# All transposes of a projection stage made by the DMA crossbar, SBUF to SBUF, instead of by TensorE

## The chip, the cores and the metric

One Trainium2 chip, all 8 cores, one launch. Each core takes half of the query rows of one of the four sequences and all of that sequence's keys and values, so the cores do the same work and don't wait for each other. The metric is the device time of the slowest core, in microseconds.

## The reference

A layer of attention and a feed-forward layer, each between two layernorms, with residuals:

```python
x = x + layernorm(attention(layernorm(x), Wqkv, Wout))     # x: 4 x 4096 x 2048
x = x + layernorm(ffn(layernorm(x), w1, w3, w2))
# attention: 16 heads of 128, qkv = x @ Wqkv.T, rotary embedding on q and k,
#            causal softmax(q k^T / sqrt(128)) v, then @ Wout.T
# ffn: w1, w3, w2 quantised to (-1, 0, 1) * mean|w|; silu(x w1^T) * (x w3^T) w2^T, hidden 5461
```

## The kernel before

Each engine has its own program, written out by one Python function in one order; waits are semaphore counts placed by hand (`b.w(engine, semaphore, count)`). Nothing reorders the instructions of an engine. The change lies in the projection stage, the first third of the program. The later stages (scores, output projection, feed-forward) are not touched.

The stage has three parts: Q (16 blocks of 128 rows), K (32) and V (32). At the start of each, the part's weights (2048 x 2048, bf16, `wsb`) are loaded on POOL's queue. Each block of rows `tb` goes through these steps; buffers are double, by the parity `par` of the block:

- `p1_loads`: SP loads the rows of x (1 MB, `xin`), and for Q and K the cosine and sine rows, whose buffers are free after the rotary step of the block two before.
- `p1_stage_ln`: layernorm. Sum on VectorE (L258), square sum on ScalarE (L260), small steps on both, and the normalised rows in bf16, `xnb` (L288). It is emitted for block tb + 1 between the two halves of block tb.
- `p1_stage_tp`: TensorE transposes `xnb` in 16 pieces of 128x128 into PSUM (L299), VectorE copies them to `xhT` (L306) in two copies. It is emitted for block tb + 1 at the end of block tb.
- Two halves `dh` of 1024 output columns: 32 matmuls each (L372, L376) into `pa`. For Q and K VectorE does the rotary step (L390, L396 twice, L400) into `qks`; for V ScalarE copies the result (L407).
- For Q and K, after both halves, TensorE transposes `qks` (L420, 8 pieces for each half), VectorE copies to `fmstg` (L428), and ScalarE's queue stores it in four DMAs to `qsp` or `ksp`. V is stored as it is, in one DMA.
- `emit_spass_tiles(2)`: two strips of w1, w3 or w2 (139 in all) are loaded by SP into two buffers; ScalarE sums their absolute values (L218), and POOL adds that to a total (L228). SP loads a strip when ScalarE is through with the one two before.

All DMAs are issued from one helper line (L133), and all waits from L128. SP's program has the loads of x, cosines and sines, and the strips, in the order above.

Of the kernel before, what the change touches and what calls it, by code (L numbers as in the profile page):

```python
# [11 lines left out]
BF16 = mybir.dt.bfloat16  # L12
# [32 lines left out]
def _r(ap, pattern, **kw):  # L45
    return ap.rearrange(pattern, **kw)
# [47 lines left out]
class Bld:  # L94
# [35 lines left out]
    def dma(self, qeng, sem, out, in_):  # L130
# [2 lines left out]
            inst = self.engobj.dma_start(out=out, in_=in_)  # L133
        return self.sig(inst, sem, 16)

    def barrier(self, state):
        for sem in ["ld", "st"] + [f"d{i}" for i in range(8)] + [f"s{i}" for i in range(4)]:
            self.w("sync", sem, self.cnt[sem])
        for sem in ["sd", "act"] + [f"s{i}" for i in range(4)]:
            self.w("scalar", sem, self.cnt[sem])  # L140
        self.w("gpsimd", "gd", self.cnt["gd"])
        self.w("gpsimd", "gq", self.cnt["gq"])
        self.w("vector", "dve", self.cnt["dve"])
        self.w("tensor", "pe", self.cnt["pe"])
        for e in ENGS:
            inst = self.engobj.nop() if self.eng == e else None
            self.sig(inst, "ph", 1)
        tgt = self.cnt["ph"]
        self.engobj.wait_ge(self.sems["ph"], tgt)
# [3 lines left out]
def emit_program(b, t):  # L153
# [3 lines left out]
    pa, pb = t["pa"], t["pb"]  # L157
# [7 lines left out]
    i = b.V.memset(t["ones_f"][:], 1.0)  # L165
# [10 lines left out]
    xnb = [bf.take(2048), bf.take(2048)]  # L176
    xhT = [bf.take(2048), bf.take(2048)]
# [61 lines left out]
    pe_ptfree = {}  # L239
# [10 lines left out]
    xnb_cons = {}  # L250
    xhT_mm = {}

    PT = [pb[:, 0:512].bitcast(BF16), pb[:, 512:1024].bitcast(BF16)]

    def ln_normalize(xsrc, dst_bf, par, rows=128):
        sb = ln_ring[par % 2]
        c_sq_prev = None
# [32 lines left out]
        return b.sig(i, "dve")  # L290

    def xhat_transposes(par):
        b.w("vector", "pe", xhT_mm.get(par, 0))
        for g in range(2):
            b.w("tensor", "dve", pe_ptfree.get(g, 0))
            last = None
            for j8 in range(8):
                j = g * 8 + j8
                i = b.T.transpose(PT[g][:, j8 * 128:(j8 + 1) * 128],  # L299
                                  xnb[par][:, j * 128:(j + 1) * 128],  # L300
                                  t["identsb"][:])
                if i is not None:
                    last = i
            c = b.sig(last, "pe")
            b.w("vector", "pe", c)
            i = b.V.tensor_copy(xhT[par][:, g * 1024:(g + 1) * 1024], PT[g][:])  # L306
            pe_ptfree[g] = b.sig(i, "dve")
        xhT_done[par] = b.cnt["dve"]

    parts = [("q", 0, NB_Q), ("k", 2048, NB_K), ("v", 4096, NB_K)]  # L310
    for pidx, (part, poff, nblk) in enumerate(parts):
# [30 lines left out]
        def p1_stage_ln(tb):  # L342
            par = tb % 2
            b.w("vector", f"d{par}", xld_map[tb])
            b.w("scalar", f"d{par}", xld_map[tb])
            b.w("vector", "pe", xnb_cons.get(par, 0))
            cnorm = ln_normalize(xin[par][:], xnb[par][:], tb)
            xin_free[par] = (cnorm, b.cnt["act"])
            cnorm_map[tb] = cnorm

        def p1_stage_tp(tb):
            par = tb % 2
            b.w("tensor", "dve", cnorm_map[tb])
            xhat_transposes(par)
            xnb_cons[par] = b.cnt["pe"]

        p1_loads(0)
        p1_stage_ln(0)
# [1 line left out]
        for tb in range(nblk):  # L360
            par = tb % 2
            if tb + 1 < nblk:
                p1_loads(tb + 1)
            c_cs = ccs_map.get(par, 0)
            for dh in range(2):
                b.w("tensor", "act", vevac_done.get((dh,), 0))
                b.w("tensor", "dve", rope_done.get(("t1", dh), 0))
                b.w("tensor", "gd", wld)
                b.w("tensor", "dve", xhT_done[par])
                last = None  # L370
                for ec in range(16):
                    i = b.T.matmul(pa[:, dh * 1024: dh * 1024 + 512],  # L372
                                   xhT[par][:, ec * 128:(ec + 1) * 128],
                                   wsb3[:, ec, dh * 1024: dh * 1024 + 512],
                                   start=(ec == 0), stop=(ec == 15))
                    i2 = b.T.matmul(pa[:, dh * 1024 + 512: dh * 1024 + 1024],  # L376
                                    xhT[par][:, ec * 128:(ec + 1) * 128],
                                    wsb3[:, ec, dh * 1024 + 512: dh * 1024 + 1024],
                                    start=(ec == 0), stop=(ec == 15))
                    last = i2 if i2 is not None else i  # L380
                c_mm = b.sig(last, "pe")
                mm_done[(par, dh)] = c_mm
                paH = pa[:, dh * 1024:(dh + 1) * 1024]
                if part in ("q", "k"):
                    b.w("vector", "pe", c_mm)
                    b.w("vector", f"d{2 + par}", c_cs)
                    pa3 = _r(paH, "p (h d) -> p h d", h=8)
                    t13 = _r(t1f[dh][:], "p (h d) -> p h d", h=8)
                    cosb = bcast_mid(ctile[par][:], 8)
                    i = b.V.tensor_tensor(t13, pa3, cosb, ALU.mult)  # L390
                    b.sig(i, "dve")
                    for hf in range(2):
                        ov = half_view(t2f[dh][:], 8, hf)
                        iv = half_view(paH, 8, 1 - hf)
                        sv = half_bcast(stile[par][:], 8, hf)
                        i = b.V.tensor_tensor(ov, iv, sv, ALU.mult)  # L396
                        b.sig(i, "dve")
                    b.w("vector", "dve", b.cnt["dve"])
                    b.w("vector", "pe", qks_free.get(dh, 0))
                    i = b.V.tensor_add(qks[dh][:], t1f[dh][:], t2f[dh][:])  # L400
                    c = b.sig(i, "dve")
                    rope_done[("t1", dh)] = c
                    rope_done[(par, dh)] = c
                else:
                    b.w("scalar", "pe", c_mm)
                    b.w("scalar", f"s{2 + par}", vstg_free.get(par, 0))
                    i = b.A.activation(vstg[par][:, dh * 1024:(dh + 1) * 1024],  # L407
                                       paH, AF.Copy)
                    vevac_done[(dh,)] = b.sig(i, "act")
                if dh == 0 and tb + 1 < nblk:  # L410
                    p1_stage_ln(tb + 1)
            xhT_mm[par] = b.cnt["pe"]
            if part in ("q", "k"):
                for dh in range(2):
                    b.w("tensor", "dve", rope_done[(par, dh)])
                    b.w("tensor", f"s{par}", fmstg_free.get(par, 0))
                    b.w("tensor", "dve", pe_ptfree.get(dh, 0))
                    last = None
                    for j in range(8):
                        i = b.T.transpose(PT[dh][:, j * 128:(j + 1) * 128],  # L420
                                          qks[dh][:, j * 128:(j + 1) * 128],
                                          t["identsb"][:])
                        if i is not None:
                            last = i
                    cpe = b.sig(last, "pe")
                    qks_free[dh] = cpe
                    b.w("vector", "pe", cpe)
                    i = b.V.tensor_copy(  # L428
                        fmstg[par][:, dh * 1024:(dh + 1) * 1024], PT[dh][:])
                    pe_ptfree[dh] = b.sig(i, "dve")  # L430
                sp = t["qsp"] if part == "q" else t["ksp"]
                b.w("scalar", "dve", b.cnt["dve"])
                dst = _r(sp, "(h d) T -> d h T", d=128)[:, :, tb * 128:(tb + 1) * 128]
                srcv = _r(fmstg[par][:], "p (h d) -> p h d", h=16)
                fmstg_free[par] = dma3(b, "scalar", f"s{par}", dst, srcv, 4)
            else:
                b.w("scalar", "act", b.cnt["act"])
                vstg_free[par] = b.dma("scalar", f"s{2 + par}",
                                       t["vsp"][tb * 128:(tb + 1) * 128, :],
                                       vstg[par][:])  # L440
            if tb + 1 < nblk:
                p1_stage_tp(tb + 1)
            emit_spass_tiles(2)
# [627 lines left out]
def build_program():  # L1071
# [33 lines left out]
    with ExitStack() as ctx:  # L1105
# [10 lines left out]
        t["pa"] = En(nc.psum_tensor("pa", [128, 2048], F32))  # L1116
        t["pb"] = En(nc.psum_tensor("pb", [128, 2048], F32))
        sem_names = (["ld", "gd", "sd", "st", "pe", "dve", "act", "gq", "ph"]
                     + [f"d{i}" for i in range(8)] + [f"s{i}" for i in range(4)])
        sems = {n: En(nc.semaphore(n)) for n in sem_names}  # L1120
        for val, idx in t["consts"].items():
            nc.const_aps.register(F32, val, t["cpool"][:, idx:idx + 1])
# [116 lines left out]
```

How the kernel before makes its waits and increments, by code:

```python
    def sig(self, inst, sem, n=1):  # L117
        self.cnt[sem] += n
        if inst is not None:
            inst.then_inc(self.sems[sem], n)
        return self.cnt[sem]
# [1 line left out]
    def w(self, eng, sem, val):  # L123
        if val <= 0:
            return
        assert val <= self.cnt[sem], (sem, val, self.cnt[sem])
        if self.eng == eng:
            self.engobj.wait_ge(self.sems[sem], val)
# [7 lines left out]
    def barrier(self, state):  # L136
        for sem in ["ld", "st"] + [f"d{i}" for i in range(8)] + [f"s{i}" for i in range(4)]:
            self.w("sync", sem, self.cnt[sem])
        for sem in ["sd", "act"] + [f"s{i}" for i in range(4)]:
            self.w("scalar", sem, self.cnt[sem])
        self.w("gpsimd", "gd", self.cnt["gd"])
        self.w("gpsimd", "gq", self.cnt["gq"])
        self.w("vector", "dve", self.cnt["dve"])
        self.w("tensor", "pe", self.cnt["pe"])
        for e in ENGS:
            inst = self.engobj.nop() if self.eng == e else None
            self.sig(inst, "ph", 1)
        tgt = self.cnt["ph"]
        self.engobj.wait_ge(self.sems["ph"], tgt)
```

## Time and profile before

| | |
|---|---|
| median of 3 runs | 6899.23 us (6884.95 to 7127.08) |
| span of the profiled execution, slowest core | 6884.1 us |
| spans of the other cores | 6859.1 to 6884.0 us |
| mean granted TensorE clock, slowest core | 0.834 |
| TensorE busy | 4857.2 us, 71% |
| VectorE busy | 2250.7 us, 33% |
| ScalarE busy | 1417.3 us, 21% |

The table's busy shares are means over stages with different limits; the parts of the projection stage are shown apart below. The profile gives the span of its execution, from the first to the last instruction; it lies 0.85 us under the lowest of the runs. A granted clock of 1.00 is 2.4 GHz, the level below it 1.2 GHz.

### The profile page before, as it was taken

Reading aid. Unit: us, or ns where it says so; the run is one execution under the profiler, and the core shown is the slowest. Engines: PE = TensorE matmul, PEld = TensorE weight load, DVE = VectorE, ACT = ScalarE, POOL = GpSimd, SP = SyncE. Lnnn points to the kernel's source line nnn. Section 1 sums busy time; section 2 is a strip of 40 time slices with the busy share of each in tenths; the row PEclk is TensorE's granted clock in tenths of the full one; section 3 lists DMA queues with packets and bytes.
Section 4 is the critical chain, followed back from the end, with each engine's and each line's share of the span. In section 5 each row is a group of like instructions: output and inputs, shape, how many; then the busy total and the mean of one; then the engine's idle time right before and its main releaser. Section 6 shows DMA issues by size and latency. Waiting matters only on the chain.

```text
span 6884.1 us, 58985 instructions; the slowest of 8 cores (6859.1 to 6884.1 us)
## 1 busy us (share of the span) xinstructions
PE 4857.2 (71%) x20684; PEld 1972.0 (29%) x20684; DVE 2250.7 (33%) x2417; ACT 1417.3 (21%) x1543; POOL 56.5 (1%) x175
## 2 busy tenths in 40 slices
PE   4765777759954455566579983554999999786566
PEld 2332333324420011111112221222444444333233
DVE  3544555523336655544432222332000000010122
ACT  1221222235311122233345540111000000000000
POOL 0000000000000000000000000000000000000000
PEclk9877888879976677777789996777999999898788
DMA  6455444466445545544433215333222222345544
GB/s 144 134 148 122 145 133 137 144 177 235 154 144 184 188 161 172 183 154 154 170 121 80 72 34 120 92 92 107 56 56 64 56 55 55 110 135 168 170 149 147
DMA packets 763499, 881.28 MB, mean 128 GB/s; under 512 B 538368, under 2 KB 629972, under 8 KB 715302
## 3 DMA queue, kind: packets, MB, share of 16 engines
q1 hardware_dynamic: 552540, 678.95, 31.7%
q10 hardware_dynamic: 177396, 165.01, 7.1%
q0 software_dynamic: 33280, 33.56, 3.4%
q8 instruction: 177, 2.90, 0.2%
q14 instruction: 106, 0.87, 0.1%
HBM read 729.18 MB, written 181.75 MB: 132 GB/s over the span
## 4 chain that ended last, share of the span: by engine, by line
PE 61%; DVE 17%; DMA 7%; issue 7%; ACT 5%; another core or an unknown queue 2%; SPq 1%; ACTq 1%; DVEq 0%; POOL 0%; POOLq 0%
PE pa L882 9%; PE pb L899 9%; PE pa L372 7%; PE pa L376 6%; PE pb L631 5%; PE pb L627 5%; PE pa L589 4%; PE pa L985 4%; PE pb L985 4%; ACT BFA L601 3%; DVE BFA L528 3%; PE pb L749 2%; PE pa L749 2%; PE pb L660 2%; DVE FAA L390 2%
## 5 line engine op out<-in xcount | busy, mean ns | idle before, releaser
L372 PE MATMUL pa<-BFA 128*128 128x512 bf16 x2560 | 1018.2, 398 | 251.6 <-DMA BFA<-wqkvT 173.5
L627 PE MATMUL pb<-BFA 128*128 128x512 bf16 x1280 | 551.0, 430 | 705.6 <-ACT BFA L601 454.6
L376 PE MATMUL pa<-BFA 128*128 128x512 bf16 x2560 | 1014.5, 396 | 0.0
L601 ACT ACTIVATE BFA<-pa,biascsb 128x1024 bf16<-128x1024 f32 x640 | 705.1, 1112 | 1442.6 <-DVE BFA L528 683.5
L882 PE MATMUL pa<-BFA 128*128 128x512 bf16 (+1 forms) x2752 | 603.0, 380 | 36.7 <-DMA BFA<-r3sp 36.7
L899 PE MATMUL pb<-BFA 128*128 128x512 bf16 (+1 forms) x2752 | 601.0, 379 | 0.0
L985 PE MATMUL pa<-BFA 128*128 128x512 bf16 (+1 forms) x1376 | 365.2, 389 | 259.8 <-DMA BFA<-w2rsp 239.2
L631 PE MATMUL pb<-BFA,ones_b 128*1 128x512 bf16 x1280 | 533.7, 417 | 0.0
L909 DVE SCALAR_TENSOR_TENSOR BFA<-pb,stats,BFA 128x2048 bf16<-128x2048 f32 (+1 forms) x43 | 101.1, 2351 | 1127.9 <-PE pb L899 1127.9
L611 DVE TENSOR_TENSOR BFA<-BFA 128x512 bf16<-128x512 bf16 x512 | 195.2, 422 | 837.1 <-ACT BFA L601 837.0
L589 PE MATMUL pa<-BFA 128*128 128x512 bf16 x1280 | 424.1, 425 | 20.3 <-DMA BFA<-vsp 20.3
L627 PEld LDWEIGHTS pb<-BFA 128*128 128x128 bf16 x1280 | 127.4, 100 | 1085.2 <-issue 1079.9
L372 PEld LDWEIGHTS pa<-BFA 128*128 128x128 bf16 x2560 | 260.0, 102 | 591.9 <-issue 322.4
L882 PEld LDWEIGHTS pa<-BFA 128*128 128x128 bf16 (+1 forms) x2752 | 271.3, 99 | 361.4 <-issue 39.7
L899 PEld LDWEIGHTS pb<-BFA 128*128 128x128 bf16 (+1 forms) x2752 | 270.4, 98 | 323.6
L985 PE MATMUL pb<-BFA 128*128 128x512 bf16 (+1 forms) x1376 | 360.4, 385 | 0.0
L218 ACT ACTIVATE BFA<-FAA 128x2048 bf16<-128x2048 f32 (+1 forms) x139 | 247.3, 1779 | 531.3 <-DVE BFA L306 436.8
L376 PEld LDWEIGHTS pa<-BFA 128*128 128x128 bf16 x2560 | 259.0, 101 | 320.3 <-issue 47.9
L528 DVE SCALAR_TENSOR_TENSOR BFA<-FAA,stats 128x2048 bf16<-128x2048 f32 (+1 forms) x139 | 304.2, 2189 | 14.9 <-DVE FAA L523 0.5
L890 ACT ACTIVATE BFA<-pa,stats 128x2048 bf16<-128x2048 f32 (+1 forms) x43 | 84.6, 1967 | 1076.5 <-PE pa L882 1076.5
L390 DVE TENSOR_TENSOR FAA<-pa,FAA 128x1024 f32<-128x1024 f32 x96 | 117.3, 1221 | 553.8 <-PE pa L376 553.8
L420 PE MATMUL pb<-identsb,BFA 128*128 128x128 bf16 x768 | 77.9, 263 | 279.7 <-DVE BFA L400 279.7
(83 smaller groups left out, 3368.9 us busy)
## 6 DMA issues: line engine op xcount, KB each, us to landing
FAA<-w2T SPq DMA_DIRECT2D x84, 1024.0 KB, 7.1
BFA<-w2rsp SPq DMA_DIRECT2D x336, 256.0 KB, 2.6
FAA<-w1T SPq DMA_DIRECT2D x64, 1024.0 KB, 8.9
FAA<-x_tok SPq DMA_DIRECT2D x64, 1024.0 KB, 8.5
FAA<-w3T SPq DMA_DIRECT2D x64, 1024.0 KB, 9.7
BFA<-vsp SPq DMA_DIRECT2D x160, 256.0 KB, 8.0
FAA<-x_own SPq DMA_DIRECT2D x32, 1024.0 KB, 9.2
BFA<-wqkvT POOLq DMA_DIRECT2D x24, 1024.0 KB, 38.4
```

What stands on the lines that cost most here:

```text
L372: i = b.T.matmul(pa[:, dh * 1024: dh * 1024 + 512], xhT[par][:, ec * 128:(ec + 1) * 128], wsb3[:, ec, dh * 1024: dh * 1024 + 512], start=( ...
L376: i2 = b.T.matmul(pa[:, dh * 1024 + 512: dh * 1024 + 1024], xhT[par][:, ec * 128:(ec + 1) * 128], wsb3[:, ec, dh * 1024 + 512: dh * 1024 + ...
L390: i = b.V.tensor_tensor(t13, pa3, cosb, ALU.mult)
L528: i = b.V.scalar_tensor_tensor(rstg[slot][0:rows, 0:fw], qtl[slot][0:rows, 0:fw], stats[0:rows, thb + 1:thb + 2], sqscr2[slot][0:rows, 0:f ...
L589: i = b.T.matmul(pa[:, (2 * pr + kt % 2) * 512:(2 * pr + kt % 2 + 1) * 512], kwin[ring][:, kt * 128:(kt + 1) * 128], qwin[ring][:], start= ...
L601: i = b.A.activation(ptv, pa[:, pr * 1024:(pr + 1) * 1024], AF.Exp, bias=bc2, scale=SCL)
L627: i = b.T.matmul(ovb, vwin[ring][:, kt * 128:(kt + 1) * 128], PTr[ptr][:], start=(kt == 0), stop=(kt == KT - 1))
L631: i = b.T.matmul(lq[0:1, :], t["ones_b"][:], PTr[ptr][:], start=(kt == 0), stop=(kt == KT - 1))
L749: i = b.T.matmul(X[:, o0:o0 + 512], attT[par][:, ec * 128:(ec + 1) * 128], wosb3[:, ec, o0:o0 + 512], start=(ec == 0), stop=(ec == 15))
L882: i = b.T.matmul(pa[0:hw, tq * 512:(tq + 1) * 512], r13[:, ec, :], x2T3[:, ec, tq * 512:(tq + 1) * 512], start=(ec == 0), stop=(ec == 15))
L899: i = b.T.matmul(pb[0:hw, tq * 512:(tq + 1) * 512], r33[:, ec, :], x2T3[:, ec, tq * 512:(tq + 1) * 512], start=(ec == 0), stop=(ec == 15))
L985: i = b.T.matmul(PS[tb][:, f2 * 512:(f2 + 1) * 512], lhs, w2s[ring][0:hw, f2 * 512:(f2 + 1) * 512], start=(hc == 0), stop=(hc == NHC - 1))
```

## The change

A helper `dma_t` issues a transposing DMA from SP. The 16 transposes and two copies per block of `xnb` become one DMA of 128x2048 from `xnb` to `xhT`, with a semaphore for each parity (t0, t1). The transposes and copies of `qks` become one DMA of 128x1024 for each half from `qks` to `fmstg`, with a semaphore for each half (u0, u1). PSUM and the identity matrix are no longer used for this. The waits move with the work: SP waits for the rotary step, for the spill that frees `fmstg`, for the layernorm and for the matmuls that free `xhT`; TensorE waits for t, ScalarE for u0 and u1 before the spill, VectorE for t before it overwrites `xnb` and for u before it overwrites `qks`. SP's program now has, per block of Q or K: the loads of x, cosines and sines, u0, u1, t, and the strips.

```diff
 
+    def dma_t(self, sem, out, in_):
+        inst = None
+        if self.eng == "sync":
+            inst = self.engobj.dma_start_transpose(out=out, in_=in_)
+        return self.sig(inst, sem, 16)
+
     def barrier(self, state):
-        for sem in ["ld", "st"] + [f"d{i}" for i in range(8)] + [f"s{i}" for i in range(4)]:
+        for sem in ["ld", "st"] + [f"d{i}" for i in range(8)] + [f"s{i}" for i in range(4)] + ["t0", "t1", "u0", "u1"]:
             self.w("sync", sem, self.cnt[sem])
...
     xhT_mm = {}
-
-    PT = [pb[:, 0:512].bitcast(BF16), pb[:, 512:1024].bitcast(BF16)]
 
...
     def xhat_transposes(par):
-        b.w("vector", "pe", xhT_mm.get(par, 0))
-        for g in range(2):
-            b.w("tensor", "dve", pe_ptfree.get(g, 0))
-            last = None
-            for j8 in range(8):
-                j = g * 8 + j8
-                i = b.T.transpose(PT[g][:, j8 * 128:(j8 + 1) * 128],
-                                  xnb[par][:, j * 128:(j + 1) * 128],
-                                  t["identsb"][:])
-                if i is not None:
-                    last = i
-            c = b.sig(last, "pe")
-            b.w("vector", "pe", c)
-            i = b.V.tensor_copy(xhT[par][:, g * 1024:(g + 1) * 1024], PT[g][:])
-            pe_ptfree[g] = b.sig(i, "dve")
-        xhT_done[par] = b.cnt["dve"]
+        b.w("sync", "pe", xhT_mm.get(par, 0))
+        xhT_done[par] = b.dma_t(f"t{par}", _r(xhT[par][:], "p (c t) -> p c t", c=16),
+                                xnb[par][:])
 
...
             b.w("scalar", f"d{par}", xld_map[tb])
-            b.w("vector", "pe", xnb_cons.get(par, 0))
+            b.w("vector", f"t{par}", xnb_cons.get(par, 0))
             cnorm = ln_normalize(xin[par][:], xnb[par][:], tb)
...
             par = tb % 2
-            b.w("tensor", "dve", cnorm_map[tb])
+            b.w("sync", "dve", cnorm_map[tb])
             xhat_transposes(par)
-            xnb_cons[par] = b.cnt["pe"]
+            xnb_cons[par] = xhT_done[par]
 
...
                 b.w("tensor", "gd", wld)
-                b.w("tensor", "dve", xhT_done[par])
+                b.w("tensor", f"t{par}", xhT_done[par])
                 last = None
...
                     b.w("vector", "dve", b.cnt["dve"])
-                    b.w("vector", "pe", qks_free.get(dh, 0))
+                    b.w("vector", f"u{dh}", qks_free.get(dh, 0))
                     i = b.V.tensor_add(qks[dh][:], t1f[dh][:], t2f[dh][:])
...
                 for dh in range(2):
-                    b.w("tensor", "dve", rope_done[(par, dh)])
-                    b.w("tensor", f"s{par}", fmstg_free.get(par, 0))
-                    b.w("tensor", "dve", pe_ptfree.get(dh, 0))
-                    last = None
-                    for j in range(8):
-                        i = b.T.transpose(PT[dh][:, j * 128:(j + 1) * 128],
-                                          qks[dh][:, j * 128:(j + 1) * 128],
-                                          t["identsb"][:])
-                        if i is not None:
-                            last = i
-                    cpe = b.sig(last, "pe")
-                    qks_free[dh] = cpe
-                    b.w("vector", "pe", cpe)
-                    i = b.V.tensor_copy(
-                        fmstg[par][:, dh * 1024:(dh + 1) * 1024], PT[dh][:])
-                    pe_ptfree[dh] = b.sig(i, "dve")
+                    b.w("sync", "dve", rope_done[(par, dh)])
+                    b.w("sync", f"s{par}", fmstg_free.get(par, 0))
+                    qks_free[dh] = b.dma_t(
+                        f"u{dh}",
+                        _r(fmstg[par][:, dh * 1024:(dh + 1) * 1024],
+                           "p (h t) -> p h t", h=8), qks[dh][:])
                 sp = t["qsp"] if part == "q" else t["ksp"]
-                b.w("scalar", "dve", b.cnt["dve"])
+                for dh in range(2):
+                    b.w("scalar", f"u{dh}", qks_free[dh])
                 dst = _r(sp, "(h d) T -> d h T", d=128)[:, :, tb * 128:(tb + 1) * 128]
...
         sem_names = (["ld", "gd", "sd", "st", "pe", "dve", "act", "gq", "ph"]
-                     + [f"d{i}" for i in range(8)] + [f"s{i}" for i in range(4)])
+                     + [f"d{i}" for i in range(8)] + [f"s{i}" for i in range(4)]
+                     + ["t0", "t1", "u0", "u1"])
         sems = {n: En(nc.semaphore(n)) for n in sem_names}
```

## Rows read from the trace of the kernel before

**Rows 1.** Busy time, clock and DMA of the parts Q, K and V.

```profile
78.00:500.00 422.00, 300.78 (x1536) 151.64 (x1536) 222.80 (x272) 95.16 (x128) 12.41 (x39) 0.83 0.45 133
553.00:1391.00 838.00, 603.64 (x3056) 302.94 (x3056) 443.10 (x538) 186.15 (x251) 12.16 (x64) 0.82 0.42 134
1452.00:1965.00 513.00, 476.78 (x2548) 228.92 (x2548) 163.83 (x216) 222.94 (x275) 8.16 (x43) 1.00 0.46 175
```

**Rows 2.** Chain that ended last, two K blocks: start us, us, what.

```profile
607.36 1.24 DVE BFA L400
608.95 1.01 PE pb L420 x8
609.96 0.85 PE pb L299 x8
612.02 0.70 DVE BFA L306
612.86 0.38 PE pa L372
...
620.10 1.23 DVE FAA L390
...
631.58 1.24 DVE BFA L400
...
637.08 0.58 PE pa L372
...
647.10 1.23 DVE FAA L390
```

**Rows 3.** The same columns as rows 1, over one block's matmuls each.

```profile
612.86:626.70 13.84, 13.84 (x65) 6.29 (x66) 6.14 (x7) 5.33 (x6) 0.38 (x2) 1.00 0.69 250
637.08:653.00 15.92, 15.92 (x61) 6.62 (x62) 5.72 (x5) 5.90 (x6) 0.38 (x2) 0.82 0.60 195
```

**Rows 4.** Timeline of VectorE: rotary steps after the short idle time, first and last.

```profile
138.86 1.22 DVE L390 TENSOR_TENSOR FAA<-pa,FAA 128x1024 f32<-128x1024 f32 x1 [7.39 <-PE pa L376]
...
1343.78 1.22 DVE L390 TENSOR_TENSOR FAA<-pa,FAA 128x1024 f32<-128x1024 f32 x1 [7.39 <-PE pa L376]
```

**Rows 5.** Timeline of all engines, two V blocks.

```profile
1613.16 0.38 PE L372 MATMUL pa<-BFA 128*128 128x512 bf16 x1 [1.10 <-DVE BFA L306]
...
1621.30 1.90 ACT L260 ACTIVATE BFA<-FAA 128x2048 bf16<-128x2048 f32 x1
...
1625.47 1.35 DVE L288 TENSOR_SCALAR BFA<-FAA,stats 128x2048 bf16<-128x2048 f32 x1 [0.97 <-ACT stats L284]
...
1629.22 0.38 PE L372 MATMUL pa<-BFA 128*128 128x512 bf16 x1 [1.10 <-DVE BFA L306]
...
1640.89 1.35 DVE L288 TENSOR_SCALAR BFA<-FAA,stats 128x2048 bf16<-128x2048 f32 x1 [0.70 <-ACT stats L284]
```

**Rows 6.** Timeline of SP's queue: a K block, then a V block.

```profile
617.51 0.33 SPq L133 DMA_DIRECT2D FAA<-x_tok  x1
...
1614.98 2.75 SPq L133 DMA_DIRECT2D FAA<-w2T  x2
1617.89 0.33 SPq L133 DMA_DIRECT2D FAA<-x_tok  x1
```

**Rows 7.** DMA issues of the whole span: KB each, median us to landing.

```profile
FAA<-x_tok SPq DMA_DIRECT2D x64, 1024.0 KB, 8.5
...
BFA<-wqkvT POOLq DMA_DIRECT2D x24, 1024.0 KB, 38.4
...
ksp<-BFA ACTq DMA_DIRECT2D x128, 128.0 KB, 2.6
vsp<-BFA ACTq DMA_DIRECT2D x32, 512.0 KB, 2.7
```

**Rows 8.** Timeline of ScalarE's queue: one K spill.

```profile
610.84 2.09 ACTq L133 DMA_DIRECT2D ksp<-BFA  x4
```

**Rows 9.** DMA issues, columns as rows 7, from 500 to 1300 us.

```profile
BFA<-wqkvT POOLq DMA_DIRECT2D x2, 1024.0 KB, 29.3
```

## The prediction

> **What bounds the kernel now.** I read the granted clock and busy time by part first, because the change touches only the first third of the span: Q (16 row blocks, 422 us), K (32, 838 us) and V (32, 513 us) [rows 1]. TensorE is busy 71 to 72% of Q and K at a mean clock of 0.82 to 0.83, but 93% of V at 1.00. So one block of K and one of V must be costed separately.
>
> The chain of waits shows a K block [rows 2]. The rotary step of the second half ends at 608.60. Then come 1.01 us of Q/K transposes, from 609.96 the transposes of the next block's normalised rows in two groups, a 0.70 us copy, and the next projection matmul starts at 612.86: 4.26 us after the rotary step. It takes 7.24 us to the rotary step of the first half (620.10), and from there VectorE alone carries the chain: rotary, layernorm of the next block, rotary, 12.7 us to 632.82. VectorE, not the matmuls of the second half, is late there. A second kind of block differs in one piece: its first half takes 10.02 us (637.08 to 647.10). The granted clock is 1.00 over the matmuls of the first block and 0.82 over those of the second [rows 3], so the second begins at the lower of the two levels, 1.2 instead of 2.4 GHz, after TensorE stood mostly idle since the end of its matmuls. Of the 46 blocks of Q and K that follow another in their part, 20 wait the short time (7.39 us) and 26 the long one (about 10.1) [rows 4].
>
> In V there is no rotary step. A block takes 16.06 us (1613.16 to 1629.22), all at full clock. The layernorm of the next block waits on ScalarE for the evacuation of the first half: Square begins at 1621.30, and the normalised rows are ready at 1626.82 and 1642.24, that is 13.66 and 13.02 us after the block's first matmul (mean 13.3), only just ahead of the transposes [rows 5].
>
> Last, the DMA queue of SP. The strips of w1, w3 and w2 and the next x block are issued in one run behind each other: in V, x starts 2.91 us after the first strip [rows 6]. These loads are now a whole block ahead: the x block issued at 617.51 is normalised only after 647.10 [rows 2, 6].
>
> **The change part by part.** Removed per Q or K block: 16 + 16 transposes and four VectorE copies; per V block 16 and two. In their place SP issues, per Q or K block, a transpose of 128x1024 for each half (u0, u1) and one of 128x2048 (t), and per V block one t. The removed work is all inside the 4.26 us and the V gap; nothing else on TensorE or VectorE gets shorter, because VectorE's copies stand in those gaps too. The chain becomes: rotary ends, SP issues u1, then t (whose input was ready long before, but which stands behind u1 in SP's program), t lands, matmul. u0 is issued when the rotary step of the first half ends, beside the second half's matmuls, and costs nothing as long as it and the loads ahead of it are through before u1.
>
> The trace has no crossbar transpose, so it must be bounded. Low end: a plain store of 512 KB in one DMA lands in 2.7 us [rows 7] and one issue costs 0.33 us [rows 6]. Then u1 and t land 3.4 us after the first issue (two issues and 2.7). Near end: the K spill moves the same 512 KB in 256-byte runs; its four DMAs take 2.09 us to issue [rows 8] and the last lands 2.6 us later [rows 7]. That prices t at 4.7 us and the pair at 1.05 + 2.1 + 2.6 = 5.75. Far end: the slowest transfer in the trace, the projection weights, takes 38.4 us per MB at the median [rows 7], 19.2 us per 512 KB; the pair is then 28.8 us (768 KB). I take the near row, since a transpose also touches 256-byte pieces, with its issue doubled: the spill has such short runs on one side only (its SBUF side is 1 KB long), a transpose cuts both. That is 2.1 us of issue for u, 4.2 for t, 2.6 to land: pair 8.9 us, t alone 6.8.
>
> Q and K: 8.9, and 0.2 for two semaphores (0.35 passes between the rotary step and the transpose that waits for it [rows 2]), against 4.26 is +4.84 us per block, x46 = +223 us. TensorE now stands idle longer before each block, without its transposes, so I let all blocks start at the lower level: 20 blocks x 2.78 us (10.02 minus 7.24) = +56.
>
> V has two loops. By TensorE: 13.3 us to the normalised rows, then t, 6.8, and 0.2: 20.3 against 16.06, +4.3. By SP: its program has t before the strips and the next x, so SP no longer runs ahead; they are issued only when t has been. From one t to the next: 4.2 issue of t, 2.91 to the issue of x, 8.5 to its landing [rows 7], 1.9 Square, 3.3 to the normalised rows (3.62 in that block, 0.64 less in the other [rows 5]), 0.1: 20.9, +4.8. The strips (139, two a block) last into V's 22nd block, so 21 blocks go by the second and 10 by the first: 101 + 43 = +144. Behind SP's waits in Q and K stand the same loads, but 12.7 us of VectorE work cover them there; if that cover failed, the layernorm would wait for x as in V. ScalarE waits for u0 and u1 before the spill, and queued behind that are two strip sums and the next Square, which VectorE needs only after the next block's first half (10.02 us) and its rotary step: nothing, at this price.
>
> Sum: 223 + 56 + 144 = +423 us. The profiled execution spans 6884.1 us, beside a lowest run of 6884.95 and a median of 6899.23, 0.2% above; added to the median, 7322 us. The first t of each part is hidden in the wait for the part's weights (38.4 us a MB [rows 7]): nothing.
>
> **Rivals.** (1) The crossbar runs as plain copies do. At the low end the pair costs 3.6 with semaphores against 4.26: -0.7 x 46 = -32; V by SP 0.33 + 16.6 + 0.1 = 17.0, +1.0 x 21, by TensorE +0.1 x 10: +22. In all -10: 6889 us, no change. This is the case on the other side. It decides at a pair of 4.1 us in Q and K. For it: the source is SBUF, and bursts of loads show the queue not full on average [rows 1]. Against it: the nearest row with short runs is already 5.75. The Trainium skill, "Advanced Engine Details and Errata", X-Bar Transpose (TRN2), says that transposes run about as fast as regular DMAs, which is this rival; no run here shows it yet.
>
> (2) The pieces are made one by one, and the transposes become the bound of Q, K and V. At the price of the K part's own weights, 29.3 us per MB [rows 9], the pair is 22.0 us: +17.9 x 46 = 825; clock 56; V 13.5 + 14.65 = 28.15, +12.1 x 31 = 375; and V's blocks lose the full clock at their start, 2.78 x 31 = 86: +1342, 8241 us. At the far end: (29.0 - 4.26) x 46 = 1138, 56, (13.5 + 19.2 - 16.06) x 31 = 516, 86: +1796, 8695. For it: every short run of a transpose must be scattered over 128 partitions, which no row does. Against it: the slow row is a load that another queue's software issues into a full engine set. The Trainium skill, "VectorE: DVE Perf Modes", The three transpose paths, gives 1309 ns for one 128x128 by the crossbar and 390 on TensorE; sixteen of them in a row would be 20.9 us for t, an estimate, and the sum by it 8870. The trace has TensorE at 8 such transposes in 0.85 us [rows 2], 0.11 each in a row, faster than that page's figure.
>
> (3) The doubled issue is too much and the near price holds: 1.69 x 46 = 78, clock 56, V +2.7 x 21 and +2.1 x 10 = 78: +212, 7111 us. I count it with the forecast, as its lower half.
>
> **How the numbers follow.** Forecast with (3), 7040 to 7700: 0.60. Rival 1, within 2% (138 us; about what a measurement can tell from no change): 0.17. Rival 2, above 7700: 0.21. Faster by over 2%: 0.02, since even a free pair (-4.06 x 46 = -187) would leave V bound by its loads. So slower 0.81. The range takes in most of rival 1 and the 29.3 us per MB of rival 2, 6930 to 8300, and leaves out some 0.17: the fastest part of rival 1 and the far end.
>
> **What would show it.** Right: DMA issues of SP of about 2 and 4 us; 9 us from the rotary step to the next matmul in K; V blocks of 20 to 21 us with the x load on the chain; every K block's first half taking 10 us. Wrong: a pair under 4.1 us (rival 1), or u0 still in the queue when u1 is issued, and K blocks over 40 us (rival 2). An effect outside the first 1965 us would have no step here at all.

## The result and the profile after

The changed kernel takes 7214.92 us at the median of five runs, the kernel before 6899.23 at the median of its five. Runs in which one die kept a lower clock than the other are left out of all comparisons here, and where an experiment had no other run, the spans of the other die's four cores are given. That leaves three runs of each, 7199.89 to 7214.92 us (median 7209.37) against 6884.95 to 6899.23 (median 6895.81): +314 us, a ratio of 1.0456 with a 95% interval of 1.0437 to 1.0475. The profiled execution spans 7213.4 us, 329.3 more than the 6884.1 of before.

Nearly all of it lies in the projection stage. The parts on the slowest cores, measured in VectorE's timeline from the first rotary step of a part to its last (V: from the second block's normalised rows to the last block's, 30 steps):

| | Q | K | V, 30 blocks |
|---|---|---|---|
| before | 392.0 us | 808.8 us | 479.6 us |
| after | 442.1 | 906.7 | 656.4 |
| difference | +50.1 | +97.9 | +176.8 |

Q's first rotary step comes 9.4 us sooner (at 78.7 us instead of 88.0), and the pauses between the parts are some 3 us longer. So at the last normalised rows of V the changed kernel is 318.7 us behind. The other 10.6 come later, where the eight cores of one kernel differ by 20 us (before) or 33 us (after) anyway. V, with half as many transposes per block as Q and K, loses most. The windows of the changed kernel (columns as in [rows 1]; K, then V with strips, then V without) show the granted clock at 0.77 in K, where it was 0.82, and at 0.84 to 0.85 in V, where it was 1.00 [rows 1]:

```profile
605.00:1525.00 920.00, 510.31 (x2042) 212.82 (x2040) 356.51 (x411) 184.90 (x246) 11.78 (x62) 0.77 0.56 155
1620.00:2100.00 480.00, 350.43 (x1392) 145.79 (x1390) 91.50 (x110) 179.39 (x218) 8.18 (x43) 0.84 0.60 185
2100.00:2280.00 180.00, 139.21 (x550) 57.83 (x551) 33.27 (x40) 35.71 (x49) 0.00 (x0) 0.85 0.36 100
```

The chain of waits over a K block, which answers to [rows 2]: start, length, what. The matmuls are L363 now, the rotary step L381 to L391.

```profile
708.07 1.24 DVE BFA L391
...
709.41 1.22 SPq L139
...
710.78 4.88 DMA BFA<-BFA
...
715.80 0.58 PE pa L363
...
725.74 1.22 DVE FAA L381
...
738.55 1.22 SPq L139
...
739.92 4.91 DMA BFA<-BFA
...
744.96 0.59 PE pa L363
...
753.98 1.22 DVE FAA L381
```

The rotary step ends at 709.31 and the next block's matmuls begin at 715.80: 6.49 us instead of 4.26. Over the 46 blocks of Q and K on this core the mean is 6.91, against 4.28 on the core profiled before. SP issues u1 for 1.22 us, then t, which lands 4.88 us after its issue begins. The first halves take 9.94 and 9.02 us, both at the lower clock level at first (matmuls of 0.58 and 0.59 us); in the kernel before, 7.24 and 10.02 us took turns [rows 2]. All 46 blocks begin at the lower level now, and their first halves take 9.38 us on the mean, against 8.80. VectorE's piece between them is the same 12.7 us.

V with strips goes by another chain. In it stands the issue of t, but neither t's flight nor TensorE:

```profile
1764.61 3.30 SPq L139
1768.01 1.13 SPq L133
1769.24 0.38 SPq L133
1769.77 11.25 DMA FAA<-x_tok
1781.53 2.30 DVE stats L262
...
1785.71 1.36 DVE BFA L292
1787.19 1.86 SPq L139
```

SP spends 3.30 us on t, then issues two strips and x; x lands 11.25 us later, the layernorm follows, and only then can the next t be issued: 22.58 us from t to t. The 20 blocks with strips in the table's 30 take 22.1 us each on the mean of the eight cores, against 16.0. The timeline at the first matmul of a V block with strips and of one without, with the issue of its t (idle time and releaser in brackets):

```profile
1770.82 0.59 PE L363 MATMUL pa<-BFA 128*128 128x512 bf16 x1 [7.21 <-DMA BFA<-BFA]
1771.19 0.63 PE L367 MATMUL pa<-BFA 128*128 128x512 bf16 x1
...
1771.62 0.63 PE L363 MATMUL pa<-BFA 128*128 128x512 bf16 x1
...
2203.01 2.17 SPq L139 DMA_TRANSPOSE BFA<-BFA  x1
...
2208.19 0.59 PE L363 MATMUL pa<-BFA 128*128 128x512 bf16 x1 [4.36 <-DMA BFA<-BFA]
```

TensorE stood 7.21 or 4.36 us (4.2 to 8.1 over all of V on this core), and both blocks begin with matmuls 0.43 us apart, at the lower level. In the kernel before it stood 1.10 [rows 5], and the clock was 1.00 throughout [rows 1]. The DMA issues (KB each, median us to landing), which answer to [rows 7], and the transposes of V with strips alone (duration of the issue in ns, minimum, median, maximum; then the landing):

```profile
FAA<-x_tok SPq DMA_DIRECT2D x64, 1024.0 KB, 10.9
...
BFA<-wqkvT POOLq DMA_DIRECT2D x24, 1024.0 KB, 33.4
...
ksp<-BFA ACTq DMA_DIRECT2D x128, 128.0 KB, 11.1
vsp<-BFA ACTq DMA_DIRECT2D x32, 512.0 KB, 4.6
...
BFA<-BFA SPq DMA_TRANSPOSE x176, 3.3
```

```profile
L139 SPq DMA_TRANSPOSE BFA<-BFA x22: 1360/2028/4092, 1632.1 to 2099.6; - x22
...
DMA to landing us min/median/max: 4.9/5.9/7.5
```

x lands 10.9 us after its issue instead of 8.5, and the K spill, on ScalarE's queue, 11.1 instead of 2.6. The weights land sooner, after 33.4 instead of 38.4 [rows 7], which fits Q's earlier start; why they do was not tried.

### The profile page after: what moved, and what is told of

Same layout as the page of the kernel before. It is cut to its first block, busy times and chain, and to the rows that moved or that the text cites. A ratio compares the mean times of both kernels' runs of the same rounds, so it can differ in the third digit from the quotient of the medians.

```text
span 7213.4 us, 54367 instructions; the slowest of 8 cores (7151.8 to 7213.4 us)
## 1 busy us (share of the span) xinstructions
PE 4767.1 (66%) x18636; PEld 1822.4 (25%) x18636; DVE 2083.1 (29%) x2161; ACT 1420.2 (20%) x1543; POOL 57.6 (1%) x175
## 3 DMA queue, kind: packets, MB, share of 16 engines
q1 hardware_dynamic: 820316, 746.08, 36.3%
## 4 chain that ended last, share of the span: by engine, by line
PE 51%; DVE 16%; DMA 15%; issue 7%; ACT 5%; SPq 3%; another core or an unknown queue 1%; ACTq 1%; DVEq 0%; POOL 0%; POOLq 0%
PE pa L864 8%; PE pb L881 8%; PE pb L613 5%; PE pb L609 4%; PE pa L571 4%; DMA BFA<-BFA 4%; PE pa L967 4%; PE pb L967 4%; PE pa L363 4%; PE pa L367 4%; ACT BFA L583 3%; DVE BFA L510 3%; DMA FAA<-x_tok 3%; DVE stats L262 2%; SPq L133 2%
## 5 line engine op out<-in xcount | busy, mean ns | idle before, releaser
L363 PE MATMUL pa<-BFA 128*128 128x512 bf16 x2560 | 1078.5, 421 | 992.2 <-DMA BFA<-BFA 765.4
L367 PE MATMUL pa<-BFA 128*128 128x512 bf16 x2560 | 1072.0, 419 | 0.0
L363 PEld LDWEIGHTS pa<-BFA 128*128 128x128 bf16 x2560 | 272.4, 106 | 1391.7 <-issue 1154.7
L571 PE MATMUL pa<-BFA 128*128 128x512 bf16 x1280 | 423.0, 424 | 17.8 <-DMA BFA<-vsp 17.8
L381 DVE TENSOR_TENSOR FAA<-pa,FAA 128x1024 f32<-128x1024 f32 x96 | 117.2, 1221 | 883.7 <-PE pa L367 883.7
L367 PEld LDWEIGHTS pa<-BFA 128*128 128x128 bf16 x2560 | 270.8, 106 | 356.1 <-issue 113.9
L262 DVE TENSOR_REDUCE stats<-FAA 128x1 f32<-128x2048 f32 x80 | 182.5, 2281 | 524.2 <-DMA FAA<-x_tok 515.2
## 6 DMA issues: line engine op xcount, KB each, us to landing
FAA<-x_tok SPq DMA_DIRECT2D x64, 1024.0 KB, 10.9
BFA<-wqkvT POOLq DMA_DIRECT2D x24, 1024.0 KB, 33.4
```

The lines of the kernel that those rows point to most:

```text
L262: i = b.V.reduce_sum(stats[:, sb + 0:sb + 1], xsrc, axis=AX.X)
L363: i = b.T.matmul(pa[:, dh * 1024: dh * 1024 + 512], xhT[par][:, ec * 128:(ec + 1) * 128], wsb3[:, ec, dh * 1024: dh * 1024 + 512], start=( ...
L367: i2 = b.T.matmul(pa[:, dh * 1024 + 512: dh * 1024 + 1024], xhT[par][:, ec * 128:(ec + 1) * 128], wsb3[:, ec, dh * 1024 + 512: dh * 1024 + ...
L571: i = b.T.matmul(pa[:, (2 * pr + kt % 2) * 512:(2 * pr + kt % 2 + 1) * 512], kwin[ring][:, kt * 128:(kt + 1) * 128], qwin[ring][:], start= ...
```

## The experiments

My theory after the trace: the crossbar transpose is cheap, and the loss comes from where it stands. In Q and K, t waits in SP's program behind u1, and TensorE waits for t; in V, the loads wait in SP's program behind t. The rivals: the transposes' own traffic slows everything beside it; and the clock, which fell because TensorE no longer has its transposes. Each kernel below is the changed kernel with one edit, or, where it says so, the kernel before with one. They ran in three later jobs, without the changed kernel beside them. The kernel before took 6885 to 6977 us over the four jobs, so totals of two jobs that lie less than that apart say little, and small effects are read from the parts of the traces.

**t before u1.**

```diff
                 for dh in range(2):
+                    if dh == 1 and tb + 1 < nblk:
+                        p1_stage_tp(tb + 1)
                     b.w("sync", "dve", rope_done[(par, dh)])
...
-            if tb + 1 < nblk:
+            if tb + 1 < nblk and part == "v":
                 p1_stage_tp(tb + 1)
```

> In Q and K, SP issues t before u1 instead of behind it; V as in the changed kernel. Theory of the queue order (t stands behind a wait for the rotary step that it does not need): t's input is ready 3.7 us before the rotary step ends, t needs some 5 us from issue to landing, so a K block's gap from the rotary step to the next matmul falls from 6.5 to about 1.6 us: 4.9 x 46 = 225 us less than the changed kernel, about 6990. Rival, the crossbar's traffic itself slows the blocks (more packets beside the same loads): the packets are the same, so no more than 50 us less, above 7165.

Measured: 6948, 6961 and 6961 us, 249 us under the changed kernel's 7209. The K part takes 735.8 us on the slowest core, less than before the change (808.8), with as many packets as in the changed kernel. The timeline shows why; L292 ends the layernorm, L421 the rotary step:

```profile
907.20 1.35 DVE L292 TENSOR_SCALAR BFA<-FAA,stats 128x2048 bf16<-128x2048 f32 x1 [0.70 <-ACT stats L288]
...
908.67 4.94 SPq L139 DMA_TRANSPOSE BFA<-BFA  x2
...
911.05 1.22 DVE L421 TENSOR_TENSOR BFA<-FAA 128x1024 bf16<-128x1024 f32 x1 [0.17 <-DVE FAA L417]
...
913.14 0.58 PE L393 MATMUL pa<-BFA 128*128 128x512 bf16 x1 [8.60 <-DMA BFA<-BFA]
...
921.68 1.23 DVE L411 TENSOR_TENSOR FAA<-pa,FAA 128x1024 f32<-128x1024 f32 x1 [9.40 <-PE pa L397]
```

The chain of the same stretch gives t's flight:

```profile
908.67 4.33 DMA BFA<-BFA
```

t is issued 0.1 us after the layernorm and lands at 913.00, 0.7 us after the rotary step (912.27). The matmul follows 0.87 us after that step, where it was 4.26 [rows 2] and then 6.49. Most of the transpose now lies beside VectorE's work. The place in the queue was the cost in Q and K; the traffic rival is out there. The clock did not come back with the shorter wait: all first halves still begin at the lower level (8.54 us in this block, 9.73 on the core's mean).

**V's transposes back on TensorE.** `xhat_transposes` of the kernel before is used where `part` is V.

```diff
-            b.w("sync", "dve", cnorm_map[tb])
-            xhat_transposes(par)
+            if part in ("q", "k"):
+                b.w("sync", "dve", cnorm_map[tb])
+                xhat_dma(par)          # as in the change
+            else:
+                b.w("tensor", "dve", cnorm_map[tb])
+                xhat_pe(par)           # as in the kernel before
```

> Only V's 31 transposes of the normalised rows go back to TensorE (and V's first); Q and K as in the changed kernel. If Q and K cost 139 us and V about 185, as the lengths of the parts in the two traces say, this is 185 below the changed kernel, about 7030. If V's loss came from something that Q and K leave behind (state of the queues, late strips), V stays above 20 us a block and the time stays above 7150.

Measured: 7024 to 7039 us, median 7026, 183 below the changed kernel. V's 30 blocks take 478.9 us, K stays at 907.4. So the loss divides into V's 183 and some 131 of Q and K, and the two don't touch each other.

**TensorE kept at its transposes.** The identity is transposed into unused PSUM, 8 + 24 times per Q or K block and 16 per V block, at the places of the kernel before.

```diff
+            if part in ("q", "k"):
+                dummy_transposes(8)
+                b.w("tensor", "dve", rope_done[(par, 1)])
+                dummy_transposes(24)
+            elif tb + 1 < nblk:
+                b.w("tensor", "dve", cnorm_map[tb + 1])
+                dummy_transposes(16)
```

> The changed kernel, with TensorE doing the same number of transposes at the same places as the kernel before, of the identity into an unused piece of PSUM that nothing reads and nothing waits for. Theory (part of the loss is the clock that falls while TensorE stands idle): K's first halves come back from 9.5 to about 8.8 us on average, 0.7 x 46 = 32 us, and V's blocks without strips start at full clock, 2.8 x 9 = 25 us; V's blocks with strips wait for x and gain nothing: 40 to 60 us less, about 7160. Rival, the clock does not hang on these transposes: no change, 7200 to 7230.

Measured: 7186 and 7191 us, some 21 below the changed kernel: less than I had expected, and not in K. K takes 908.6 us against 906.7 (889 to 909 on the eight cores, against 889 to 908); its first halves are no shorter, although TensorE does the transposes again:

```profile
702.63 0.61 PE L325 MATMUL pb<-identsb 128*128 128x128 bf16 x8
709.10 2.72 PE L325 MATMUL pb<-identsb 128*128 128x128 bf16 x24 [5.86 <-DVE BFA L421]
```

So in K putting the transposes back does not by itself bring the clock back. V's 30 blocks go from 656.4 to 641.7 us on these cores, from 652.4 to 642.7 on the mean of the eight. But in the first experiment, whose V is that of the changed kernel, that mean is 645.8; so what the transposes are worth in V lies somewhere between 3 and 10 us. What the clock costs a V block can be read here: two of the last eight on this core run at full clock throughout and take 18.2 and 18.3 us; the others, whose first 4 to 6 us lie wholly or partly at the lower level, take 19.9 to 20.2.

**Loads ahead of t in V.** At the end of a V block SP issues its strips and the x block after next, then t.

```diff
         p1_loads(0)
+        if part in ahead:                      # ("v",)
+            p1_loads(1)
...
-            if tb + 1 < nblk:
+            if tb + 1 < nblk and part not in ahead:
                 p1_loads(tb + 1)
...
+            if part in ahead:
+                emit_spass_tiles(2)
+                if tb + 2 < nblk:
+                    p1_loads(tb + 2)
             if tb + 1 < nblk:
                 p1_stage_tp(tb + 1)
-            emit_spass_tiles(2)
+            if part not in ahead:
+                emit_spass_tiles(2)
```

> In V, SP issues the strips and the x block after next before t, so that its loads run ahead again; nothing else changes. Theory (V's blocks with strips are bound by loads that SP issues only after t): these 21 blocks fall from 22.3 us to those of V's last blocks, 20.6, or less where the clock stays up (17.7): 36 to 97 us less, 7120 to 7180. Rival, t's own latency is what binds V: no change, or slower because t now queues behind 3 MB of loads.

Measured: 7168 and 7177 us, some 37 below. V's 30 blocks take 614.6 us (core 5), 42 less, or 20.5 a block, with or without strips; on the mean of the eight cores they fall from 652.4 to 612.8. The timeline of VectorE and SP:

```profile
1712.02 1.35 DVE L292 TENSOR_SCALAR BFA<-FAA,stats 128x2048 bf16<-128x2048 f32 x1 [0.70 <-ACT stats L288]
...
1713.50 1.89 SPq L139 DMA_TRANSPOSE BFA<-BFA  x1
...
1718.14 2.75 SPq L133 DMA_DIRECT2D FAA<-w2T  x2
...
1721.05 0.33 SPq L133 DMA_DIRECT2D FAA<-x_tok  x1
```

t is issued 0.13 us after the normalised rows are there, and the strips at 1718.14 are those of the next block: SP runs ahead again. The lost order explains 42 us of V's 177. The other 135 are 4.5 us in each of 30 blocks. About half of that is t's latency: from the normalised rows to the matmul it is 5.3 us instead of 2.9. The other half lies between the block's first matmul and the next normalised rows, 15.2 us instead of 13.0; nearly all blocks begin at the lower clock level, and in the two blocks above that ran at full clock it was 13.0 again.

**Every t of V twice.** The second goes into `fmstg`, which V doesn't use; only the normalisation two blocks on waits for it.

```diff
+        if part == "v":
+            b.w("sync", f"s{par}", fmstg_free.get(par, 0))
+            xnb_cons[par] = (f"u{par}", b.dma_t(f"u{par}",
+                _r(fmstg[par][:], "p (c t) -> p c t", c=16), xnb[par][:]))
```

> The changed kernel with every t of V issued a second time right behind the first, into a buffer that V doesn't use; the next block's normalisation waits for it, nothing else does. Theory (V's blocks with strips are bound by what SP issues behind t): the twin puts off strips and x by its issue of 1.9 to 3.4 us, so 21 blocks take 24.2 to 25.7 instead of 22.3 and the last ones stay at 20.5: 40 to 70 us more than the changed kernel, 7250 to 7280. Rival (t's own latency binds): no change.

Measured: 7285 us, in one run. V's 30 blocks take 678.9 to 689.0 us on the eight cores, 29.6 more on the mean than in the changed kernel; the blocks without strips stay at 20.5. That is less than the 40 to 70 I expected. The total, just over the expected range, comes near it by accident: two cores lose some 55 us more behind V, which the edit doesn't touch, and the other six span 7201 to 7235. SP's timeline, two blocks:

```profile
1773.67 7.01 SPq L139 DMA_TRANSPOSE BFA<-BFA  x2
1780.79 0.98 SPq L133 DMA_DIRECT2D FAA<-w2T  x2
1781.92 0.33 SPq L133 DMA_DIRECT2D FAA<-x_tok  x1
1798.64 5.81 SPq L139 DMA_TRANSPOSE BFA<-BFA  x2
```

Over the blocks with strips of all cores, x is issued 7.6 us after t instead of 4.6, but a block is only 1.3 us longer: x lands in 10.1 us instead of 11.6, and its rows are normalised 0.3 us sooner after that. So the loads behind t do bind these blocks, as the theory has it, but more than half of a delay is given back, which I had not expected; why x lands sooner, I did not try.

**Only u by the crossbar,** and **only t of Q and K.** The rest as in the kernel before, V with it. In the first, the edit of V above stands for all three parts:

```diff
-            if part in ("q", "k"):
+            if part in ():
```

In the second, that edit stays as it was, and the transposes and copies of `qks` are those of the kernel before:

```diff
-                    qks_free[dh] = b.dma_t(
...
+                    for j in range(8):
+                        i = b.T.transpose(PT[dh][:, j * 128:(j + 1) * 128], ...
```

> Only the transposes of the rotated Q and K rows (u0, u1) are made by the crossbar; those of the normalised rows by TensorE in all parts. Theory (what costs is a crossbar transpose that TensorE waits for; u is waited for only by the spill): V is as in the kernel before, 16.0 us a block, and in Q and K the gap shrinks from 4.26 us to the two copies, some 1.7: 2.5 x 46 = 115 us less than before, about 6785. Rival, every crossbar transpose costs by its traffic: u is over a third of the bytes (24 of 64 MB), so a third of the loss of 316 us, about 7000.

> Only t of Q and K by the crossbar; u and V's transposes by TensorE. Theory of the queue order: t is issued when the layernorm ends and lands before or about 1.5 us after the rotary step, while TensorE transposes u there: gap 1.5 to 2 us, 105 to 125 us less than before, about 6785. Rival, t's latency counts wherever t stands (5 us as in the changed kernel): gap 6.5 as in the changed kernel, about 7030.

Only u: 6800 to 6802 us, against 6919 of the kernel before in the same job. K takes 747.8. The chain of a K block shows what is left of the gap: the two copies of the normalised rows (L318) straight behind the rotary step:

```profile
882.25 0.06 DVE BFA L421
...
883.39 1.29 DVE BFA L318 x2
...
894.67 1.23 DVE FAA L411
```

The crossbar still moves 25 of the changed kernel's 67 MB, and the kernel is faster than before: the traffic by itself is not the price. Only t: the four cores of one die span 6729 to 6756 us. It ran once more for a time of all eight.

> The kernel with only t of Q and K by the crossbar once more, for its time against the kernel before. If the parts of its trace add up (Q 362.6 instead of 392.0 us, K 731.7 instead of 808.8, V unchanged), 6899 less 106: 6790 or a little less where more first halves start at full clock. Rival, u by the crossbar is the better half (6802 measured with u alone): 6800 or more.

Measured: 6757, 6767 and 6773 us, against 6927 and 6936 of the kernel before in the same job, 2.4% less; against the 6885 to 6899 of the first job it is 1.9%. Q takes 360.4 us from its first rotary step to its last (392.0 before), K 723.5, V 479.2. The chain of a K block:

```profile
863.25 1.24 DVE BFA L421
...
864.84 1.01 PE pb L441 x8
865.85 0.43 PE pa L393
...
875.35 1.22 DVE FAA L411
```

The rotary step ends at 864.49 and the next matmul starts at 865.85: 1.36 us instead of 4.26. The transpose is not in the chain at all. This is the fastest of the versions tried. The rival of that run's expectation, that u is the better half, is out (6800 to 6802 with only u).

**Both repairs,** t before u1 and V on TensorE.

> Both repairs together: in Q and K all transposes by the crossbar with t issued before u1, in V by TensorE. If the two add up, the changed kernel less 249 and less 183: about 6780, 1.6% under the kernel before. If they don't (V's gain needs Q and K's slowness), 6850 or more.

Measured: the four cores of one die span 6771 to 6788 us, which agrees with 6780; V's 30 blocks take 478.9 us and K 731.4 (core 5). The two effects add up.

## Why the prediction was right, and where it was off

The forecast was 7322, that is +423, in a range of 6930 to 8300; the measured time is 7215, +316 (+314 between the runs compared here). The paths and the signs of the terms were right, their sizes not, nor is the reason given for the clock shown: the gaps of Q and K at 223 for 121, the clock at 56 for 27, V at 144 for 177. That the error in V offsets part of the other two is luck.

- **"its issue doubled": too dear.** The pair was priced at 8.9 us; from the issue of u1 to the landing of t it is 6.25 in the block shown (709.41 to 715.66) and 6.65 on the mean of the 46. The issue of u takes 1.22 us, not 2.1; that of t lies between 1.4 and 4.1 in V instead of at 4.2. The near price without the doubling, 5.75, was closer. The gap grew by 2.63 us (6.91 less 4.28) instead of 4.84: 121 us in 46 blocks, not 223. The estimate of 20.9 us for t from the Trainium skill's "VectorE: DVE Perf Modes", The three transpose paths, is out: t lands in 4.3 us in the first experiment. That transposes run like plain DMAs (the Trainium skill, "Advanced Engine Details and Errata", X-Bar Transpose (TRN2)) does not hold against a plain store of the same 512 KB, which took 2.7 [rows 7]; the K spill of 512 KB in 256-byte runs, 4.7 by the prediction's sum [rows 7, 8], is close.
- **All blocks at the lower level: right, the price half.** All 46 blocks begin at the lower level. Their first halves take 9.38 us on the mean, not 10.02, so they grew by 0.58 us from 8.80: 27 us, where I had 1.2 per block (56 / 46). My reason, a TensorE that stands idle longer and without its transposes, is not shown. On the eight cores of the kernel before, 167 of the 368 blocks have a first half under 8 us. With as many transposes at the same places, but the longer wait, it is 4. With the wait at 0.9 us (t before u1), but no transposes, it is none, and with only t, where the wait is 1.3 us and half of the transposes remain, 15. So neither the wait nor the transposes alone decides; what keeps the clock up in the kernel before stays open.
- **V by SP: the step held, with other sizes.** 20.9 us forecast, 22.58 in the block shown, 22.1 on the mean. x is issued 5.16 us after t (4.6 on the mean of such blocks), not 7.1; it lands in 11.25 (11.6), not 8.5; and from landing to normalised rows it is 6.05 (5.8), not 5.2. So x's landing, taken from a queue that ran ahead, was 3 us too cheap, and t's issue 2.5 us too dear. Putting the loads ahead took 42 us back.
- **V by TensorE: two errors that cancel.** 20.3 forecast, 20.5 measured on the mean of the last blocks, those without strips. From the issue of t to the matmul it is 5.2 us (2203.0 to 2208.2), not 6.8 and 0.2, but the blocks start at the lower level, which I had put only into rival 2. That is worth 2 us: some 15.2 to the normalised rows instead of 13.3. (The 13.3 was the mean of two blocks; in nearly all blocks of the kernel before it is the 13.0 of the second.)
- **The rivals.** Rival 1 asked for a pair under 4.1 us; it is 6.25. Rival 2 asked for some 22; u0 was long through when u1 was issued, and K blocks take 29, not over 40.

Sum by steps on the profiled cores: 121 + 27 in Q and K and 177 in V make 325, less some 6 at the starts of the parts, against 329 between the profiled executions and 314 between the medians.

## What to carry to other kernels

Moving work from an engine to a DMA trades occupancy for latency, and it pays only where something else covers that latency. So price the transfer from issue to landing at the one place where somebody waits for it, and look at which instructions stand ahead of it and behind it in the issuing queue. Here moving all transposes cost 4.6%, with t behind a wait that it didn't need in Q and K and ahead of the loads in V; moving only t of Q and K, where VectorE's work covers it, gained 1.9 to 2.4%. No version tried makes V's transposes pay: with the loads ahead of t its blocks still take 20.5 us instead of 16.0.

## What the runs showed of the hardware

- A crossbar transpose of 128x2048 bf16, SBUF to SBUF, lands in 4.3 us at the median of the 48 in the version with only t, one of 128x1024 in 3.0 at the median of the 96 in the version with only u; so 256 KB more cost 1.3 us. Beside the loads of V it is 4.9 to 7.5.
- It moves in packets of 256 bytes: SP's queue has 820316 packets and 746.08 MB instead of 552540 and 678.95. The difference is 67.1 MB in 267776 packets: 262144 of 256 bytes, and 32 for each of the 176 transposes.
- The issue of a transpose is not a fixed price: 1.22 us for each of the u in K at the median, up to 9.27 for a t issued while the weights of a part are loaded.
- The spill on ScalarE's queue landed after 11.1 us instead of 2.6. It is issued at 712.72 and x at 714.70, 2 us later, after two strips; before, x followed 6.7 us after the spill (610.84 and 617.51 [rows 6, 8]). With only u by the crossbar its median is 9.2, with only t 7.6. That the loads hold it up is a reading, not a test.
